# A rounding constant in PSUM, and a later second layer for the experts

### What is the reference?

```python
# layer 0: quantized feed-forward with a convolution along the tokens
h = bit_linear(layernorm(x), w1)            # 256 -> 1024; activations rounded to 8 bits, weights to -1, 0, 1
h = silu(depthwise_conv1d(h, width=3))      # along the 128 tokens of a sequence
x = x + tanh(g_ffn[0]) * bit_linear(h, w2)  # act_quant: round(h * 127 / max|h|), back by the inverse
...
# layer 1: 8 experts, 256 -> 128 -> 256
scores = sigmoid(xf @ gate_weight.T)        # choose 2 of 4 groups, then 2 of 8 experts, by ranks
for e in range(8):
    o = silu(xf @ gate_proj[e].T) * (xf @ up_proj[e].T) @ down_proj[e].T
    y = y + combine_w[:, e] * o             # weight 0 for experts that were not chosen
x = x + tanh(g_ffn[1]) * y
```

### What does the change do?

In the feed-forward stage `magic` moves from an SBUF column to a PSUM bank of its own, and `hid` gives up that bank: two banks instead of three. In the expert stage `a_parts` has four buffers instead of two, `down` follows two experts behind, the second-layer products of the last two experts and the residual sum move into the next step, the routing has four pieces (after experts 2, 3, 4 and 5, instead of three after 2, 3 and 4), and the normalization of the group after next stands behind expert 6 instead of ahead of the step.

```diff
-        hid = [bank(f"hid{n}") for n in range(3)]
+        hid, magic = [bank("hid0"), bank("hid1")], bank("magic")
...
-        magic, level = sb("magic", [P, 1]), sb("level", [P, 1])
+        level = sb("level", [P, 1])
...
-                    reach(pe, tap_r, t * HC + (c - 2 if c >= 3 else (-1, 0, -2)[c]))
+                    reach(pe, tap_r, t * HC + (c - 1))
...
-                            last = nc.tensor.matmul(hid[c % 3][:, :], w1t[:, d, c * P:(c + 1) * P],
+                            last = nc.tensor.matmul(hid[c % 2][:, :], w1t[:, d, c * P:(c + 1) * P],
...
-    lag, head = 2, 2
+    lag, head = 3, 4
...
-        a_parts = sb("a_parts", [P, 2, 2, GW], F16)
+        a_parts = sb("a_parts", [P, 4, 2, GW], F16)
...
             def _(pe):
...
-                        if inside(j, GROUPS):
-                            if e == 1:
-                                turn_tokens(j)
-                            if e == 2:
-                                logits(j, u)
-                            if e == 5:
-                                turn_weights(j)
-
-                        if e == 0 and inside(j - 2, GROUPS):
-                            down(j - 2, EXPERTS - 1)
-                        if e >= 1 and inside(j - 1, GROUPS):
-                            down(j - 1, e - 1)
-
-                run_steps(pe, step, 2, head, GROUPS, lag, first=1)
+                        if e == 0 and inside(s - 1, GROUPS):
+                            turn_tokens(s - 1)
+                        if e == 6 and inside(s - 1, GROUPS):
+                            turn_weights(s - 1)
+
+                        if e < 2 and inside(s - 3, GROUPS):
+                            down(s - 3, EXPERTS - 2 + e)
+                        if e >= 2 and inside(s - 2, GROUPS):
+                            down(s - 2, e - 2)
+                        if e == 1 and inside(s - 1, GROUPS):
+                            logits(s - 1, u - 1)
+
+                run_steps(pe, step, 2, head, GROUPS, lag, first=2)
...
             def _(dve):
...
-                    step = [(0, 7, 13)[piece]]
+                    step = [(0, 5, 10, 13)[piece]]
...
                     if piece == 1:
+                        rank_of(above4, equal4, rank4)
...
-                        ranks(choice, EXPERTS, above8, equal8, before8, rank8)
+                        compare(choice, EXPERTS, above8, equal8)
+                        assert step[0] == 10
+                    if piece == 2:
+                        in_front(EXPERTS, equal8, before8)
+                        rank_of(above8, equal8, rank8)
                         assert step[0] == 13
-                    if piece == 2:
+                    if piece == 3:
...
-                def step(j, u):
-                    if inside(j, GROUPS):
-                        norm(j)
+                def step(s, u):
                     for e in range(EXPERTS):
-                        if inside(j - 1, GROUPS):
-                            expert(j - 1, u - 1, e)
-                        if e == 0 and inside(j - 2, GROUPS):
-                            t = j - 2
+                        if inside(s - 2, GROUPS):
+                            expert(s - 2, u, e)
+                        if e == 0 and inside(s - 1, GROUPS):
+                            copy_turned(s - 1, u - 1)
+                        if e == 1 and inside(s - 3, GROUPS):
+                            t = s - 3
...
-                        if e == 1 and inside(j, GROUPS):
-                            copy_turned(j, u)
-                        if e in (2, 3, 4) and inside(j, GROUPS):
-                            route(j, e - 2)
-                        if e == 5 and inside(j, GROUPS):
-                            copy_weights(j, u)
-
-                run_steps(dve, step, 2, head, GROUPS, lag, first=1)
+                        if e in (2, 3, 4, 5) and inside(s - 1, GROUPS):
+                            route(s - 1, e - 2)
+                        if e == 6 and inside(s - 1, GROUPS):
+                            copy_weights(s - 1, u - 1)
+                        if e == 6 and inside(s, GROUPS):
+                            norm(s)
+
+                run_steps(dve, step, 2, head, GROUPS, lag, first=2)
...
             def _(act):
...
-                            reach(act, down_ok, n - 1)
-                            nc.scalar.activation(a_parts[:, e % 2, 0, :], act3[:, e % 2, :], ACT.Copy).then_inc(ahi_ok, 1)
-                        if e == 2 and inside(j, GROUPS):
-                            probabilities(j)
...
+                            reach(act, down_ok, n - 3)
+                            nc.scalar.activation(a_parts[:, e % 4, 0, :], act3[:, e % 2, :], ACT.Copy).then_inc(ahi_ok, 1)
+                        if e == 1 and inside(s - 1, GROUPS):
+                            probabilities(s - 1)
+                        if e == 6 and inside(s, GROUPS):
+                            split(s)
```

More of the change, by code:

```diff
@@ L923, in convolve @@
                     dst = hidden[:, u % 2, c, :].rearrange("p (t k) -> p t k", k=P)[:, :, 0:P - 1]
-                    nc.vector.scalar_tensor_tensor(out=dst, in0=hid[c % 3][:, :].rearrange("p (t k) -> p t k", k=P)[:, :, 1:P],
+                    nc.vector.scalar_tensor_tensor(out=dst, in0=hid[c % 2][:, :].rearrange("p (t k) -> p t k", k=P)[:, :, 1:P],
                                                    scalar=taps[:, c, 2:3], in1=dst, op0=ALU.mult, op1=ALU.add).then_inc(tap_r, 1)
@@ L1026, in step @@
                             n = t * HC + c
-                            src = hid[c % 3]
+                            src = hid[c % 2]
                             reach(act, hid_ok, n + 1)
@@ L1186, in _ @@
                 spread_weights(0, 0)
-                def step(j, u):
-                    if inside(j - 2, GROUPS):
-                        t = j - 2
+                def step(s, u):
+                    if inside(s - 3, GROUPS):
+                        t = s - 3
                         reach(sp, fin_ok, t + 1)
@@ L1193, in step @@
                                      m.x[:, (t * GT):(t * GT) + GT, :] if isinstance(t, int) else m.x[:, bass.ds(t * GT, GT), :]).then_inc(stored, 16)
-                    if inside(j, GROUPS):
-                        spread_weights(j, u)
-                run_steps(sp, step, 2, head, GROUPS, lag, first=1)
+                    if inside(s - 1, GROUPS):
+                        spread_weights(s - 1, u - 1)
+                run_steps(sp, step, 2, head, GROUPS, lag, first=2)
                 sp.wait_ge(stored, 16 * GROUPS)
@@ L1219, in down @@
                         for s, (part, wpart) in enumerate(terms):
-                            last = nc.tensor.matmul(dst, a_parts[:, e % 2, part, k * P:(k + 1) * P], down_t[:, wpart, e, :],
+                            last = nc.tensor.matmul(dst, a_parts[:, e % 4, part, k * P:(k + 1) * P], down_t[:, wpart, e, :],
                                                     start=(e == 0 and s == 0 and k % 2 == 0), stop=(e == EXPERTS - 1 and s == 2),
@@ L1284, in _, with step @@
                 pe.wait_ge(lo_copied, 3 * DC)
-                def step(j, u):
+                def step(s, u):
                     for e in range(EXPERTS):
-                        if inside(j - 1, GROUPS):
-                            n = (j - 1) * EXPERTS + e
+                        if inside(s - 2, GROUPS):
+                            n = (s - 2) * EXPERTS + e
                             if e == 0:
-                                reach(pe, t_copied, 2 * j)
+                                reach(pe, t_copied, 2 * (s - 1))
                             reach(pe, act1_ok, n - 1)
-                            product(gate_ps[e % 2], wt["gate"], u - 1, e).then_inc(gate_ok, 1)
+                            product(gate_ps[e % 2], wt["gate"], u, e).then_inc(gate_ok, 1)
                             reach(pe, act2_ok, n)
-                            product(up_ps, wt["up"], u - 1, e).then_inc(up_ok, 1)
-                        if inside(j, GROUPS):
-                            if e == 1:
-                                turn_tokens(j)
-                            if e == 2:
-                                logits(j, u)
-                            if e == 5:
-                                turn_weights(j)
-                        if e == 0 and inside(j - 2, GROUPS):
-                            down(j - 2, EXPERTS - 1)
-                        if e >= 1 and inside(j - 1, GROUPS):
-                            down(j - 1, e - 1)
-                run_steps(pe, step, 2, head, GROUPS, lag, first=1)
+                            product(up_ps, wt["up"], u, e).then_inc(up_ok, 1)
+                        if e == 0 and inside(s - 1, GROUPS):
[9 more added lines that the diff above has]
+                run_steps(pe, step, 2, head, GROUPS, lag, first=2)
             @block.vector
@@ L1337, in then, with compare, in_front, rank_of @@
                         reach(dve, chain, j * CH + step[0])
```

(65 more changed lines are left out.)

### What does the profiler show before the change?

One profiled execution on the slowest core, in us unless ns is written; L12 is line 12 of the kernel. 1 busy time (PEld: TensorE's weight loads), 2 busy tenths in 40 slices (PEclk: granted clock), 3 DMA queues, 4 the chain that ended last, 5 costly groups with the idle time before them and its releaser, 6 DMA issues. The chain is left out here.

```text
span 2013.8 us, 53124 instructions
## 1 busy us (share of the span) xinstructions
PE 1628.2 (81%) x20058; PEld 1113.8 (55%) x20058; DVE 1620.7 (80%) x2986; ACT 1181.7 (59%) x1912; POOL 901.8 (45%) x930
## 2 busy tenths in 40 slices
PE   1899999266666666638998999997899999999998
PEld 0677777234444444426776666775455555555555
DVE  6899999558889888876887877876778778787785
ACT  1889988287776777616877777876222222222222
POOL 1455555048788778853333333332232332332322
PEclk9999999689988998869999999998899999999999
DMA  9000000100000000000002000000221211212211
GB/s 320 17 1 0 0 0 0 43 0 1 1 0 0 0 0 0 0 16 2 3 2 66 3 3 2 3 2 2 71 79 53 94 63 53 94 63 74 83 52 63
DMA packets 45435, 66.88 MB, mean 33 GB/s; under 512 B 6272, under 2 KB 36736, under 8 KB 45312
## 3 DMA queue, kind: packets, MB, share of 16 engines
q1 hardware_dynamic: 45024, 65.05, 9.7%
q10 hardware_dynamic: 288, 0.00, 0.0%
HBM read 56.39 MB, written 8.65 MB: 32 GB/s over the span
## 5 line engine op out<-in xcount | busy, mean ns | idle before, releaser
L632 ACT ACTIVATE a_exp<-a_score_t 128x1024 f32<-128x1024 f32 x256 | 262.3, 1024 | 113.4 <-PE a_score_t L442 112.6
L1514 POOL TENSOR_TENSOR e_a_parts<-e_act,e_a_parts 128x512 f16<-128x512 f32 x128 | 150.5, 1175 | 377.5 <-ACT e_a_parts L1486 377.5
L557 DVE TENSOR_REDUCE a_maxes<-a_score 128x8 f32<-128x1024 f32 x256 | 311.2, 1216 | 0.5 <-PE a_score L425 0.5
L1486 ACT ACTIVATE e_a_parts<-e_act 128x512 f16<-128x512 f32 x128 | 80.6, 629 | 343.1 <-DVE e_act L1326 343.1
L1071 POOL TENSOR_TENSOR b_hidden<-b_hidden,b_shifted 128x508 f32<-128x508 f32 x128 | 184.9, 1445 | 145.4 <-DVE b_hidden L924 145.4
L1221 PE MATMUL e_out<-e_down_t,e_a_parts 128*128 128x256 f16 x1536 | 188.9, 273 | 18.6 <-POOL e_a_parts L1514 18.6
L1207 PE MATMUL e_up_ps<-e_n_turned,e_up_t 128*128 128x512 f16 x768 | 187.1, 380 | 5.3 <-DVE e_act L1322 5.3
L1078 POOL TENSOR_TENSOR b_hidden<-b_hidden,b_scales 128x512 f32<-128x512 f32 x128 | 188.0, 1472 | 3.1 <-ACT b_scales L1053 3.1
L1207 PE MATMUL e_gate<-e_n_turned,e_gate_t 128*128 128x512 f16 x768 | 187.9, 381 | 0.2 <-issue 0.2
L1221 PEld LDWEIGHTS e_out<-e_down_t,e_a_parts 128*128 128x128 f16 x1536 | 146.6, 98 | 59.7 <-POOL e_a_parts L1514 28.9
L690 POOL TENSOR_TENSOR a_split<-ctx,a_split 128x256 f16<-128x256 f16 (+1 forms) x64 | 42.8, 669 | 305.2 <-ACT a_split L649 305.2
(11 more groups left out here) (204 smaller groups left out, 4047.3 us busy)
## 6 DMA issues: line engine op xcount, KB each, us to landing
ctx<-e_weights SPq DMA_DIRECT2D x64, 512.0 KB, 5.6
out<-x SPq DMA_DIRECT2D x16, 512.0 KB, 2.9
x<-in_x SPq DMA_DIRECT2D x3, 2048.0 KB, 16.9
ctx<-in_ctx SPq DMA_DIRECT2D x1, 4096.0 KB, 26.8
ctx<-in_ctx SPq DMA_DIRECT2D x1, 3072.0 KB, 16.4
b_raw<-in_L_ffn_w SPq DMA_DIRECT2D x2, 1024.0 KB, 7.1
x<-in_x SPq DMA_DIRECT2D x1, 1536.0 KB, 16.4
ctx<-in_ctx SPq DMA_DIRECT2D x1, 1024.0 KB, 13.4
```

The source lines that it names most:

```text
L557: nc.vector.tensor_reduce(maxes[:, p * PAIRS:(p + 1) * PAIRS], score[:, :].rearrange("p (h k) -> p h k", k=P), AX.X, ALU.max).then_inc(max ...
L632: nc.scalar.activation(exp32[:, u % 2, 2 * p:2 * p + 2, :], score_t[:, :].rearrange("p (g n) -> p g n", g=2), ACT.Exp, scale=DH ** -0.5 / ...
L1514: nc.gpsimd.tensor_tensor(a_parts[:, e % 2, 1, :], act3[:, e % 2, :], a_parts[:, e % 2, 0, :], ALU.subtract).then_inc(alo_ok, 1)
```

### What were the times without the change?

| | us |
|---|---|
| median of 3 runs | 2035.0 (2025.68 to 2039.9) |
| the profiled execution | 2015.55 |
| its span | 2013.8 |
| busy in the span: TensorE / VectorE / ScalarE / GpSimd | 1628.2 / 1620.7 / 1181.7 / 901.8 |
| 700 to 760 us (feed-forward with convolution): the same | 40.69 / 53.56 / 43.66 / 48.16 of 60 |
| 1700 to 1960 us (experts): the same | 240.91 / 204.78 / 74.67 / 82.13 of 260 |

### What did the forecast say?

VectorE (53.56 of 60 us busy), then GpSimd, was taken to bound the feed-forward stage, TensorE (240.9 of 260 us) the experts; 2035 - 25 - 13 = 1997 us, range 1965 to 2026 us.

### Faster or slower?

The kernel now needs 3.2% less time.

| | before | after |
|---|---|---|
| median, us | 2033.62 (4 runs) | 1964.45 (1961.24 to 1971.13, 4 runs) |
| ratio of the times | | 0.9682, 95% interval 0.965 to 0.9715 |
| span of the profiled execution, us | 2013.8 | 1963.0 |
| first to last rounding in the feed-forward stage, us | 451.0 to 885.0: 434.0 | 471.9 to 869.3: 397.4 |
| expert stage, first product of an expert to the end, us | 1422.8 to 2013.8: 591.0 | 1407.6 to 1963.0: 555.4 |

What follows compares the result with a forecast made beforehand.

Steps and rivals of the forecast that it cites:

- 25 us in the feed-forward stage: Feed-forward stage: of 38 us of VectorE time freed by the constant in PSUM, 25 us were counted as saved.
- 13 us in the expert stage: Expert stage: delaying the second layer by two experts saves 17 us less about 4, so 13 us.
- the rounding's excess over its best time: Feed-forward rounding: 992 ns mean against 660 at best, read as waiting for GpSimd over SBUF; about 690 ns expected with PSUM.
- the cut from 38 to 25 us: Feed-forward stage: VectorE frees 0.30 us x 128 = 38 us; GpSimd as next limit and fewer `hid` banks leave 25 us.
- GpSimd's 23.7 us per group: Feed-forward stage: GpSimd's own time, 23.7 us per group out of about 29, was to become the next limit.
- the strongest way to a slower kernel: Feed-forward, two `hid` banks: TensorE waits, delaying ScalarE; 0.4 us x 128 chunks costs 51 us, 2048 us; slower by over 1%: 0.07.
- the wait for GpSimd's low half: Expert stage, before the second layer: TensorE's 9.4 us wait in 320 us goes; 1.07 us for each of 16 groups, 17 us.
- the 4 us that the prediction deducted for a longer start and end: Expert stage: about 4 us taken off the 17 us gain from two experts of delay, leaving 13 us.
- the wait for the routing weights stays: Expert stage: TensorE's 10.0 us wait in 320 us remains, as the last routing piece stands just as close before the transpose.
- The weights' DMA, started one expert later: Expert stage: the weights' DMA starts one expert later, but its lead should still do; no time was counted.

### Why was the prediction right in direction and short in size?

The prediction was 1997 us with a range of 1965 to 2026 us; the kernel took 1964.45 us, at the lower edge of the range. The prediction counted 25 us in the feed-forward stage and 13 us in the expert stage; they gave 36.6 and 35.6 us. The two mechanisms that it counted on were right. The first was priced too low, and beside the second a wait vanished that it had left standing.

- **The main cause in the feed-forward stage is that VectorE's rounding and GpSimd's passes no longer wait for each other over SBUF.** The prediction read the rounding's excess over its best time as waiting for GpSimd, to end with the constant in PSUM at about 690 ns. It measured 679 ns, from 1036 ns in the mean over the whole span, which is 45.3 us of VectorE's time. With the constant alone put back into SBUF the stage took 435.0 us against 397.4 us. The Trainium skill says in "SBUF — State Buffer", section "Who interferes with whom", that a VectorE instruction with two SBUF inputs contends with a GpSimd instruction that reads SBUF, and that the one issued second blocks until the first is done. The traces agree: 1.73 us for a rounding that starts second and 1.58 us for a GpSimd pass that starts second, against 0.67 and 1.26 us where neither waits.
- **The term that was mis-sized there is the cut from 38 to 25 us.** The prediction worked out 38 us for VectorE and cut them for GpSimd's 23.7 us per group, as its next limit, and for the lost bank. The stage kept 36.6 us. GpSimd's 23.7 us held its own waits for VectorE: its two passes fell from 1445 and 1472 ns to 1265 and 1319 ns over the whole span, (1.445 + 1.472) x 8 = 23.3 us to (1.265 + 1.319) x 8 = 20.7 us per group. A wait of two engines for each other stood in the profile as the duration of both. Nor would the limit have bound as it stood, for 16 groups at 23.7 us are 379 us, less than the 397.4 us that the stage takes. How the gain divides between VectorE's shorter roundings and GpSimd's shorter passes was not tested.
- **The slack lost with the third bank did not show in time.** A wait of TensorE of 0.4 us per chunk was named as the strongest way to a slower kernel, at 51 us. TensorE does wait for VectorE's convolution, 18.6 us in 320 us. But with two banks and the constant in SBUF, where it waits 18.4 us, the stage took 435.0 us against 434.0 us with three banks, less than the same code varies by. What a third bank would be worth beside the constant in PSUM was not tried: with the constant the stage holds as many banks as before.
- **In the expert stage the wait for GpSimd's low half went away as forecast.** It was 9.4 us in 320 us, priced at 17 us for 16 groups, and is 0 after. With the second layer one expert behind again the stage took 19.6 us more, 575.0 against 555.4 us. No run measures by itself the 4 us that the prediction deducted for a longer start and end.
- **The step that failed is "the wait for the routing weights stays".** It was argued from the distance of the last piece of routing to the transpose, which is one expert in both kernels. But the last piece came late because VectorE was behind with the pieces ahead of it: the expert with the longest piece took VectorE 5.42 us against 3.90 us on TensorE. With four pieces, and the transpose one expert later, the experts on VectorE start 4.23, 4.57, 3.43 and 3.94 us apart, and the 10.0 us that TensorE's products waited in 320 us are 0. With the three pieces and the earlier transpose again, and the second layer still two experts behind, the 10.0 us were back and the stage took 21.3 us more. The prediction had put this at nothing; it is about as large as the other gain of the stage. Whether shorter pieces or the added expert did it was not parted.
- **The weights' DMA, started one expert later, cost nothing that shows.** VectorE's multiplication that uses these weights waits for the DMA for 2.2 us over the whole span before and 1.8 us after. TensorE's wait before the `up` product grew from 2.7 to 6.4 us in 320 us, and the profile lays it to the multiplication `e_act` on VectorE, which reads the result of the `up` product before.

### What carries over to other kernels?

When an instruction's longest time is more than twice its median (1753 against 682 ns), look at what another engine does in those moments, and expect both partners' durations to shrink once they no longer collide: moving one operand of the rounding to PSUM took 0.36 us off each rounding in the mean and 0.15 to 0.18 us off each GpSimd pass. A busy time that holds such waits is no floor. A wait in front of a consumer is judged by adding up the producer's whole queue per slot against the consumer's pace (5.42 against 3.90 us here), not by the distance of the last instruction alone. Work that is spread between the steps of a pipeline has to be cut and placed so that a backlog is worked off before its result is asked for; not every slot has to fit (4.57 us did not).

### What was not expected of the hardware?

Very short VectorE instructions are caught in the same wait, and which ones changes with the order. In the feed-forward stage a 128x4 operation with both inputs in SBUF took 259 ns in the mean before and 1155 ns after; the row of after, from 520 to 840 us, and one case beside the GpSimd pass that it meets:

```profile
L949 DVE SCALAR_TENSOR_TENSOR b_peak_mid<-b_peak_mid,b_level 128x4 f32<-128x4 f32 x12 | 13.9, 1155 | 0.4
...
618.25 1.27 POOL L1078 TENSOR_TENSOR b_hidden<-b_hidden,b_scales 128x512 f32<-128x512 f32 x1
...
618.36 1.18 DVE L949 SCALAR_TENSOR_TENSOR b_peak_mid<-b_peak_mid,b_level 128x4 f32<-128x4 f32 x1
```

It starts 0.11 us after GpSimd and ends 0.02 us after it.

In the routing the operation that meets GpSimd's pass over `a_parts` takes about 1.1 to 1.3 us whatever its size: 1.17 us for 128x32 elements and 1.26 us for 128x256 before, where other 128x256 operations of the same kind take 0.43 us. After the change two of the three operations caught in a group are others, and the time is the same. Such an operation pays for what is left of GpSimd's pass of about 1.2 us, and not for its own elements. These meetings were left in place by the change, two of them worth about 1.0 us and one 0.8 us in each group before; what their removal would save was not tried.
